# Small vectors as column-pair reductions, powers alone on GpSimd, and a new order of a vision block

**Profiler page.** The page is one execution under the profiler, slowest core; times in us unless marked ns, Lnnn a source line. Parts: engine busy times, 40 slices in busy tenths (PEclk is TensorE's granted clock), DMA queues, the critical chain, the costliest instruction groups (busy, mean ns, idle before and its releaser), DMA issues.

```text
span 212.9 us, 3801 instructions
## 1 busy us (share of the span) xinstructions
PE 191.1 (90%) x1396; PEld 143.7 (68%) x1396; DVE 165.8 (78%) x368; ACT 136.8 (64%) x216; POOL 125.5 (59%) x101
## 2 busy tenths in 40 slices
PE   7495999679999999999999299999799999999991
PEld 2393666447756667666876167799667997897990
DVE  3439886586987498899898897999999989826633
ACT  0578699916669979597858967960756354937400
POOL 4033209337149999999984999999888340301010
PEclk9858899999999999999999979999999999999998
DMA  6999999940000000000000000000002002000202
GB/s 213 295 279 271 322 396 168 199 94 3 0 3 0 0 0 3 0 2 3 0 2 2 0 3 0 0 3 0 3 0 77 3 0 75 3 0 0 79 0 75
DMA packets 15833, 13.71 MB, mean 64 GB/s; under 512 B 10132, under 2 KB 14632, under 8 KB 15816
## 3 DMA queue, kind: packets, MB, share of 16 engines
q1 hardware_dynamic: 15520, 13.42, 24.1%
q10 hardware_dynamic: 296, 0.06, 0.2%
HBM read 9.47 MB, written 1.61 MB: 52 GB/s over the span
## 4 chain that ended last, share of the span: by engine, by line
PE 64%; DVE 12%; SPq 6%; DMA 6%; ACT 6%; ACTq 2%; issue 2%; DVEq 0%
PE pair L1414 17%; PE pair L1543 11%; PE pair L1522 8%; PE pair L1357 7%; SPq L399 6%; DMA kvg<-n_L_attn_pos_phases_dram 4%; PE pair L1506 4%; PE pair L1533 4%; PE pair L1368 3%; PE pair L1374 3%; PE pair L1456 3%; DVE arena L1083 2%; DMA x_l<-arena 2%; DVE hnb L1133 1%; ACTq L582 1%
## 5 line engine op out<-in xcount | busy, mean ns | idle before, releaser
L1083 DVE TENSOR_TENSOR_SCAN arena<-inside,arena 128x784 f32<-128x784 f32 x16 | 36.3, 2268 | 0.0
L1543 PE MATMUL pair<-dnT,arena 128*98 128x256 f16 x256 | 29.9, 273 | 0.0
L1414 PE MATMUL pair<-x_h,aw_h 128*128 128x392 f16 x88 | 29.3, 333 | 0.0
L1357 PE MATMUL pair<-x_h,tokw_hl 128*128 128x392 f16 x96 | 26.4, 343 | 3.2 <-DMA x_l<-arena 3.2
L1414 PE MATMUL pair<-x_h,aw_l 128*128 128x392 f16 x88 | 29.3, 332 | 0.0
L1414 PE MATMUL pair<-x_l,aw_h 128*128 128x392 f16 x88 | 29.3, 332 | 0.0
L1543 PEld LDWEIGHTS pair<-dnT,arena 128*98 128x98 f16 x256 | 28.1, 124 | 0.5
L1522 PE MATMUL pair<-x_h,upT 128*128 128x392 f16 x64 | 21.1, 329 | 0.9 <-DVE aw_f L1170 0.9
L1522 PE MATMUL pair<-x_l,upT 128*128 128x392 f16 x64 | 21.1, 329 | 0.0
L766 ACT ACTIVATE pair<-pair 128x784 f32<-128x784 f32 x16 | 13.0, 813 | 12.0 <-PE pair L1522 12.0
L486 POOL TENSOR_TENSOR arena<-arena,table 128x784 f32<-128x784 f32 x8 | 16.3, 2033 | 2.9 <-DVE arena L1083 2.9
(11 more groups left out here) (189 smaller groups left out, 493.4 us busy)
## 6 DMA issues: line engine op xcount, KB each, us to landing
arena<-in_x_dram SPq DMA_DIRECT2D x6, 784.0 KB, 7.7
out_dram<-aw_f SPq DMA_DIRECT2D x8, 196.0 KB
up_f<-in_L_ffn_w_up_dram SPq DMA_DIRECT2D x1, 1024.0 KB, 11.3
dn_f<-in_L_ffn_w_down_dram SPq DMA_DIRECT2D x1, 1024.0 KB, 13.2
tokw_f<-in_L_tok_W_dram SPq DMA_DIRECT2D x1, 768.0 KB, 4.8
aw_f<-in_L_attn_Wg_dram SPq DMA_DIRECT2D x1, 512.0 KB, 8.3
aw_f<-in_L_attn_Wpv_dram SPq DMA_DIRECT2D x1, 256.0 KB, 8.1
aw_f<-in_L_attn_Wk_dram SPq DMA_DIRECT2D x1, 256.0 KB, 8.5
```

The lines of the kernel that those rows point to most:

```text
L1083: nc.vector.tensor_tensor_scan(m, inside[:, :], u, 0.0, ALU.mult, ALU.add).then_inc(done, 1)
L1357: ins = mm(EMBED_AT[g][:, m, 0:TG].rearrange("p (w r) -> p w r", w=SIDE), w[:, j * D + m * 128:j * D + (m + 1) * 128], v[:, j, :].rearrang ...
L1414: ins = mm(images(o), w[:, at:at + 128], v, start=(n == 0), stop=(n == total - 1))
L1543: ins = mm(tiles(DOWN_AT[g])[:, t, :], ghl[:, f, a, t * TT:(t + 1) * TT], dnT[:, f, :], start=(f == 0 and a == 0 and t % 2 == 0), stop=(f ...
```

**Starting point.**

| | us |
|---|---|
| time, median of 3 (lowest, highest) | 214.75 (214.28, 215.53) |
| the profiled execution, own time | 214.61 |
| the profiled execution, span | 212.9 |
| TensorE busy (PE, matmul) | 191.1 (90%) |
| VectorE busy (DVE) | 165.8 (78%) |
| ScalarE busy (ACT) | 136.8 (64%) |
| GpSimd busy (POOL) | 125.5 (59%) |

**Task.**

```python
h = patches(x) @ tok_W.T + tok_b                    # 32 images of 49 tokens, 768 pixels to 256
a = layernorm(h)                                     # over 256 features
pos_ret = cos(p) * cumsum(cos(p) * (a @ Wpv + bpv)) + sin(p) * cumsum(sin(p) * (a @ Wpv + bpv))
k = tanh(a @ Wk + bk) * pi
g = sigmoid(gelu(concat(a, shift1(a)) @ Wg1 + bg1) @ Wg2 + bg2)
v = (a @ Wkv + bkv) * g
kv_ret = (cos(k) * cumsum(cos(shift1(k)) * v) + sin(k) * cumsum(sin(shift1(k)) * v)) / sqrt(max(cumsum(g), 1))
w = softmax(gelu(a @ Wb1 + bb1) @ Wb2 + bb2)
z = w[0] * pos_ret + w[1] * kv_ret                   # both over sqrt(256)
h = h + a + (layernorm(z) * ln_g + ln_b) @ Wo + bo
y = layernorm(h)
# ternary_linear: x / rms(x) times weights in {-1, 0, 1}
h = h + ternary_linear(gelu(ternary_linear(y, w_up)), w_down)
```

**Patch.**

- The small vectors of 98 x 4 that were made by GpSimd products and sums are laid side by side in memory and made by VectorE's `tensor_reduce` over pairs of columns, by ADD or MULT. GpSimd keeps only the power of each.
- The output bias of groups 2 and 3 is added by VectorE to the transposed embedding while it is in PSUM; for groups 0 and 1 GpSimd still adds it to the residual.
- 15 matmuls on a tile of zeros, whose result nothing reads, stand in two places among the first pixel transposes (`keep_warm`), after the 11 that open the kernel.
- The sum that follows GpSimd's two products is a call of its own, and the products no longer wait for each other.
- The order of calls on every engine and nearly all PSUM places are new. The phase tables and the vector columns come after the pixel rests; group 0 is embedded beside group 1, group 3 ahead of group 2; the ternary weights are prepared later.

```diff
@@ GpSimd
             def pow_rstd(g):
                 pool.wait_ge(ve_done, g + 1)
-                chained(nc.gpsimd.tensor_tensor(rstd[:, g, :], ve[:, g, :], p_minus_half[:, :], ALU.pow))
-                nc.gpsimd.tensor_tensor(nmr[:, g, :], negm[:, g, :], rstd[:, g, :], ALU.mult).then_inc(nmr_done, 1)
+                nc.gpsimd.tensor_tensor(nr[:, g, :, 1], ve[:, g, :], p_minus_half[:, :], ALU.pow).then_inc(rstd_done, 1)
...
-                chained(nc.gpsimd.tensor_tensor(halves(m), halves(m), tab, ALU.mult))
-                if i == 1:
-                    nc.gpsimd.tensor_tensor(m_pc, m_pc, m_ps, ALU.add).then_inc(pos_ret_done, 1)
+                nc.gpsimd.tensor_tensor(halves(m), halves(m), tab, ALU.mult).then_inc(pos_multiplied, 1)
+
+            def pos_sum(g):
+                pool.wait_ge(pos_multiplied, 2 * g + 2)
+                nc.gpsimd.tensor_tensor(m_pc, m_pc, m_ps, ALU.add).then_inc(pos_ret_done, 1)
...
             def pow_gc(g):
                 pool.wait_ge(gc_done, g + 1)
-                chained(nc.gpsimd.tensor_tensor(gcr[:, g, :], gc[:, g, :], p_minus_half[:, :], ALU.pow))
-                pool.wait_ge(expo_done, g + 1)
-                nc.gpsimd.tensor_tensor(kvw[:, g, :], expo[:, g, 1, :], gcr[:, g, :], ALU.mult).then_inc(kvw_done, 1)
+                nc.gpsimd.tensor_tensor(expo[:, g, 2, :], gc[:, g, :], p_minus_half[:, :], ALU.pow).then_inc(gcr_done, 1)
 
             def pow_z(g):
-                pool.wait_ge(zmv_done, g + 1)
-                chained(nc.gpsimd.tensor_scalar(zve[:, g, :], zmv[:, g, :, 1], WSCALE * WSCALE, None, ALU.mult))
-                pool.wait_ge(denom2_done, g + 1)
-                chained(nc.gpsimd.tensor_tensor(zve[:, g, :], zve[:, g, :], denom2[:, g, :], ALU.add))
+                pool.wait_ge(zve_done, g + 1)
                 nc.gpsimd.tensor_tensor(zrs[:, g, :], zve[:, g, :], p_minus_half[:, :], ALU.pow).then_inc(zrs_done, 1)
 
             def pow_h2(g):
                 pool.wait_ge(hmv_done, g + 1)
-                chained(nc.gpsimd.tensor_scalar(hmv[:, g, :, 2], hmv[:, g, :, 1], RMS_EPS * RMS_EPS,
-                                                LN_EPS * RMS_EPS * RMS_EPS, ALU.mult, ALU.add))
                 nc.gpsimd.tensor_tensor(hsq[:, g, :, :], hmv[:, g, :, 1:3], p_half[:, :, :], ALU.pow).then_inc(hsq_done, 1)
@@ VectorE
+            def h_offsets(g):
+                dve.wait_ge(rstd_done, g + 1)
+                nc.vector.tensor_reduce(nmr[:, g, :], nr[:, g, :, :], mybir.AxisListType.X, ALU.mult).then_inc(nmr_done, 1)
+
+            def biased_h(g):
+                dve.wait_ge(x1T_done, g + 1)
+                dve.wait_ge(bias_done, 1)
+                chained(nc.vector.tensor_tensor(tiles(HT_AT[g]), tiles(HT_AT[g]),
+                                                bias_T[:, :].unsqueeze(1).broadcast_to([TT, NT, D]), ALU.add))
...
+            def blend_weights(g):
+                dve.wait_ge(gcr_done, g + 1)
+                dve.wait_ge(expo_done, g + 1)
+                nc.vector.tensor_reduce(kvw[:, g, :], expo[:, g, 1:3, :].rearrange("p c t -> p t c"), mybir.AxisListType.X,
+                                        ALU.mult).then_inc(kvw_done, 1)
...
+            def z_variances(g):
+                dve.wait_ge(zmv_done, g + 1)
+                dve.wait_ge(denom2_done, g + 1)
+                chained(nc.vector.tensor_reduce(zk[:, g, :, 0], zmv[:, g, :, 1:3], mybir.AxisListType.X, ALU.add))
+                nc.vector.tensor_reduce(zve[:, g, :], zk[:, g, :, :], mybir.AxisListType.X, ALU.mult).then_inc(zve_done, 1)
...
             def stats_h2(g):
                 dve.wait_ge(h2_done, g + 1)
-                stats(lambda t: res[g][:, t * D:(t + 1) * D], hmv[:, g]).then_inc(hmv_done, 1)
+                chained(stats(lambda t: res[g][:, t * D:(t + 1) * D], hmv[:, g]))
+                chained(nc.vector.tensor_reduce(hk[:, g, :, 0], hmv[:, g, :, 1:3], mybir.AxisListType.X, ALU.add))
+                nc.vector.tensor_reduce(hmv[:, g, :, 2], hk[:, g, :, :], mybir.AxisListType.X, ALU.mult).then_inc(hmv_done, 1)
 
             def h2_factors(g):
                 dve.wait_ge(hsq_done, g + 1)
                 chained(nc.vector.tensor_reduce(hd[:, g, :], hsq[:, g, :, :], mybir.AxisListType.X, ALU.add))
-                chained(nc.vector.reciprocal(hf[:, g, :], hd[:, g, :]))
-                nc.vector.scalar_tensor_tensor(out=hnb[:, g, :], in0=hmv[:, g, :, 0], scalar=-1.0, in1=hf[:, g, :],
-                                               op0=ALU.mult, op1=ALU.mult).then_inc(hf_done, 1)
+                chained(nc.vector.reciprocal(hmv[:, g, :, 1], hd[:, g, :]))
+                nc.vector.tensor_reduce(hnb[:, g, :], hmv[:, g, :, 0:2], mybir.AxisListType.X, ALU.mult,
+                                        negate=True).then_inc(hf_done, 1)
@@ TensorE
-            keep_warm(P01[:, 0, :], 11)
+            keep_warm(P67[:, 1, :], 11)
             token_weights(0)
             token_weights(1)
             token_weights(2)
+            keep_warm(P67[:, 1, :], 8)
             x_transposes(0, 0)
+            pe.wait_ge(tokw_done, 3)
             x_transposes(0, 1)
+            keep_warm(P67[:, 1, :], 7)
             x_transposes(0, 2)
             x_transposes(0, 3)
-            pe.wait_ge(x_rest, 2)
-            vector_columns()
             pe.wait_ge(x_rest, 4)
             x_transposes(0, 4)
-            pe.wait_ge(vec_done, 1)
+            embed(0, 0)
+            embed(0, 1)
+            pe.wait_ge(x_rest, 6)
+            x_transposes(0, 5)
+            embed(0, 2)
+            pe.wait_ge(x_rest, 8)
+            vector_columns()
+            pe.wait_ge(x_rest, 10)
             embed(1, 0)
             embed(1, 1)
...
```

More of the change, by code:

```diff
@@ L291, in vit_block_program @@
         denom2_done = sem("denom2_done")
+        zve_done = sem("zve_done")
+        gcr_done = sem("gcr_done")
+        pos_multiplied = sem("pos_multiplied")
         zmv_done = sem("zmv_done")
@@ L363, in vit_block_program @@
-        LOGIT_AT = (P01[:, 0, :], P01[:, 0, :], P01[:, 1, :], P23[:, 0, :])
-        UP_AT = ((P01, P45, P01, P23), (P01, P67, P45, P67), (P45, P01, P23, P67), (P01, P67, P23, P01))
+        BIASED_BY_POOL = (0, 1,)
+        TOKW_AT = (P45[:, 0, :], P67[:, 0, :], P23[:, 0, :])
+        VEC_AT = P67[:, 0, :]
+        TABLE_AT = P45[:, 0, :]
+        BIAS_AT = P67
+        THR_AT = (P67[:, 1, :], P01[:, 0, :])
+        TERN_AT = (P01[:, 1, :], P67[:, 1, :], P67[:, 1, :], P67[:, 0, :])
+        X_AT = (P01, P23, P45, P67, P23, P45)
@@ new lines, in vit_block_program @@
+        EMBED_AT = (P01, P23, P67, P23)
+        HT_AT = (P45, P01, P45, P01)
+        X1_AT = (P45, P67, P23, P67)
+        G1_AT = (P01, P23, P23, P01)
+        KEY_AT = (P01, P45, P01, P23)
+        PV_AT = (P45, P23, P23, P01)
+        KV_AT = (P01, P45, P67, P67)
+        POS_AT = (P67, P23, P01, P23)
+        KVT_AT = (P45, P67, P67, P67)
+        Z_AT = (P45, P23, P01, P01)
+        WO_AT = (P23, P01, P01, P01)
+        X2_AT = (P23, P67, P45, P01)
+        GRAM_AT = (P01, P45, P23, P23)
@@ L367, in vit_block_program @@
+        DOWN_AT = (P45, P23, P45, P01)
+        BH_AT = (P45[:, 0, :], P45[:, 0, :], P01[:, 0, :], P45[:, 1, :])
+        GATE_AT = (P45[:, 1, :], P45[:, 1, :], P01[:, 1, :], P45[:, 1, :])
+        LOGIT_AT = (P67[:, 0, :], P01[:, 0, :], P45[:, 0, :], P23[:, 0, :])
+        UP_AT = ((P23, P45, P67, P01), (P67, P23, P45, P67), (P45, P23, P01, P67), (P01, P23, P67, P45))
         block = ctx.enter_context(nc.Block())
@@ L525, in _ @@
             weight_rests(1)
+            pow_rstd(0)
+            pow_rstd(1)
             weight_rests(2)
-            pow_rstd(0)
+            bias_res(0)
             weight_rests(3)
-            bias_res(0)
-            pow_rstd(1)
             bias_res(1)
+            pos_products(0, 0)
+            pos_products(0, 1)
             pow_rstd(2)
-            pos_products(0, 0)
-            bias_res(2)
-            pos_products(0, 1)
+            pos_sum(0)
             shifted_key_terms(0, 0)
+            pow_rstd(3)
             shifted_key_terms(0, 1)
@@ L540, in _ @@
             kv_products(0, 1)
-            pow_rstd(3)
+            pos_products(1, 0)
+            kv_sum(0)
+            pos_products(1, 1)
+            pos_sum(1)
             shifted_key_terms(1, 0)
-            pos_products(1, 0)
             shifted_key_terms(1, 1)
+            pow_gc(1)
+            kv_products(1, 0)
             pow_z(0)
-            kv_products(1, 0)
-            pos_products(1, 1)
             kv_products(1, 1)
-            bias_res(3)
-            pow_h2(0)
[L551 to L555, removed]
+            kv_sum(1)
+            pos_products(2, 0)
+            shifted_key_terms(2, 0)
+            pos_products(2, 1)
+            shifted_key_terms(2, 1)
+            pow_h2(0)
+            pos_sum(2)
+            pow_gc(2)
             pow_z(1)
             kv_products(2, 0)
-            pow_gc(2)
             kv_products(2, 1)
             pos_products(3, 0)
```

(309 more changed lines are left out.)

181 lines of the change are left out of this document (57 added, 124 removed).

**Forecast.** TensorE, busy 191.1 of 212.9 us, bounds the kernel. Start 1 to 2 us, middle gap from about 5.3 to perhaps 3, small waits 1 or less, new waits taking back about 1: 4 us less, 210.8 us, range 206 to 216.

**After the run.** New time over old: 0.9652, so faster.

The kernel after takes 207.18 us (median of 4, 207.06 to 207.75) against 214.61 us before (median of 4), a ratio of 0.9652 with a 95% interval of 0.9617 to 0.9688: about 7.5 us less. Spans of the profiled executions: 212.9 us before, 205.4 us after.

What follows compares the result with a forecast made beforehand.

Steps and rivals of the forecast that it cites:

- The term for the middle of the kernel: TensorE's middle gap, waiting for ScalarE's second normalisation, with its cold restart: from about 5.3 us to perhaps 3.
- TensorE bounds the kernel: Whole kernel: TensorE's work is not reduced, so only idle time, about 21.8 us, and time at the lower clock can go.
- The middle gap with its cold restart: TensorE's 3.7 us wait for ScalarE's second normalisation and the low clock after it: from about 5.3 us to perhaps 3.
- The start: Start of the kernel: idle matmuls and phase work put behind the pixel work give 1 to 2 us.
- The cap that the forecast named: Start: the transposing DMAs keep the second half of the embedding waiting, which caps the gain of 1 to 2 us.
- GpSimd is relieved by some 17 us: GpSimd gives up some 17 of 125.5 us, freeing blend and normalisation factors earlier, at 100 to 160 us.
- The added work on VectorE: VectorE takes two PSUM additions of about 1.2 us and short column reductions; its net load grows by 2 to 4 us.
- The small waits at 142 to 160 us: TensorE's small waits between 142 and 160 us give 1 us or less.
- new ones: New waits from the new order take back about 1 us.
- The other side, 217 us: VectorE's added work at 130 to 170 us delays TensorE, new PSUM order opens gaps: 217 us; slower has chance 0.17.

**Why the prediction was right, and what in it was off.**

The forecast was 210.8 us, 206 to 216; measured were 207.18 us. The direction and the range held; the gain of 7.5 us was forecast as 4. The term for the middle of the kernel had the right sign, but not the way by which it was won, so it is in part luck that the sum came out inside the range.

The main cause: the new order of calls keeps TensorE fed through the 3.7 us gap at 119 us, and it can do so because the new division of labour (fewer small products and bias additions on GpSimd) has GpSimd's results ready and holds VectorE's scans up less. After 50 us only the two together pay. With the new division alone, in the old order, the kernel took 216.9 us; with the new order and the old division 214.0 us; with both 207.2 us, against 214.4 us before. About 4.8 us of the gain come after 50 us and hang on this pair; about 2.7 us are won in the first 50 us by the new order. The kernel with the old division in the new order had these 2.7 us too, and gave them back between 100 and 140 us: TensorE was idle there for 6.3 us against 1.5 us, and the lower clock cost some 2.6 us more. Which of the many moved calls and PSUM places matter within the order was not run apart; that the filled gap is what counts is read from the traces.

- *TensorE bounds the kernel, and only idle time and low clock can be won.* It held: idle time fell from 21.8 to 14.3 us, and what the low clock cost from about 5.5 to 1.3 us. That the busy time is 191.1 us in both is chance, as 3.6 us of it after the change are the added idle matmuls.
- *The middle gap with its cold restart shrinks from 5.3 to about 3 us.* This term was mis-sized, and it is the largest miss. The gap went whole: waits of 0.3 and 0.2 us and a granted clock of 1.00 in 122 to 126 us, where it had been 0.57. From 100 to 140 us the idle time fell from 4.3 to 1.5 us and the low clock's 1.5 us went: 4.3 us, where 2.3 were forecast. The step took the gap for a delay that gets shorter. It was a hole in TensorE's own order: ScalarE's result (the first group's second normalisation), for which it had waited, comes no earlier (122.8 us against 122.2 us), and other work stands in its place.
- *The start gives 1 to 2 us, through the idle matmuls and the phase work put behind the pixels.* It gave about 2.7 us, and not through the idle matmuls: without them the new kernel took 206.3 us (interval of the ratio to before 0.957 to 0.968), and with them alone the old one took 213.9 us, not distinguishable from before. They raise the clock at the start (from 0.90 to 0.97 in the first 50 us of the old kernel), but work behind them waits for loads; with them alone TensorE was some 1.3 us further at 50 us and lost as much again to a lower clock in 120 to 140 us (0.83 against 0.91). The cap that the forecast named is there: TensorE waits 2.0 us for the transposing DMAs at 37 us, and the clock is 0.50 from 38 to 40 us. That the phase work gave the start's gain was seen in the traces (VectorE stood 3.65 us for the phases' load and made its first pixel rest at 17.1 us before, 11.8 us after), but was not run by itself, so this part of the cause is argued and not shown.
- *GpSimd is relieved by some 17 us and frees the blend and normalisation factors.* It fell by 12.6 us, since operations that stay got longer beside VectorE's scans (the power of the blend's variance went from 1022 to 1727 ns, the products with the position table from 2033 to 2367 ns). The relief was needed: the small products given back cost 3.6 us, two bias additions 4.5 us. What it freed was also another thing than forecast: the third group's positional sum, which TensorE's transposes in the former gap need, ended at 119.4 us, and at 124.7 us with both loads back. TensorE waited 1.6 us for it then. It waited longer, 2.6 us, for a result of VectorE behind a scan that GpSimd's products stretched from 2.50 to 4.99 us; the forecast had no term for such meetings of the two engines.
- *The added work on VectorE costs 2 to 4 us of its time.* Alone it did: 165.8 to 169.6 us, and the kernel was slower. In the new order VectorE was busy for 165.3 us: its 16 scans took 2083 ns in the mean instead of 2268 ns, 3.0 us in all. With either half of GpSimd's load back in the new order they took 2297 and 2433 ns, so it is the lighter GpSimd that shortens them.
- *The small waits at 142 to 160 us give 1 us or less, new ones take 1 us.* From 140 to 160 us the idle time of 2.1 us went to nothing, twice what was forecast; from 50 to 100 us it grew from 0.4 to 2.2 us, more than forecast.
- *The other side, 217 us, if VectorE's added work lands where it releases TensorE.* Something like it happened in the kernel with the new division alone: 216.9 us, with a wait of 1.7 us for VectorE at 162 us (0.9 us before) and the middle gap ending 1.6 us later. In the new order with the new division neither wait is there.

**What to carry to other kernels.**

A gap of the bounding engine in a fixed order can be filled by other work as well as be shortened; then ask which engine must deliver what is put there, and whether it is free. A load moved between engines can be worth nothing, or less, until the order uses the earlier result (here 216.9 us alone, 207.2 us with the order, 214.4 us before), so measure order and division in all four combinations. Idle matmuls that keep the clock up gained nothing here (206.3 us without them, 207.2 us with them): what followed them waited for loads and not for TensorE.

**What was not expected of the hardware.**

A product or sum of 98 x 4 elements on GpSimd takes 0.20 us, or 1.7 us if a scan on VectorE is under way; and the scan waits in its turn. GpSimd in the kernel with the old division in the new order:

```profile
100.35 1.70 POOL L501 TENSOR_TENSOR arena<-arena,key_c 128x784 f32<-128x784 f32 x1
102.02 1.70 POOL L519 TENSOR_SCALAR zve<-zmv 98x4 f32<-98x4 f32 x1
103.81 0.20 POOL L521 TENSOR_TENSOR zve<-zve,denom 98x4 f32<-98x4 f32 x1
```

VectorE in the same kernel:

```profile
100.35 3.35 DVE L1117 TENSOR_TENSOR_SCAN arena<-inside,arena 128x784 f32<-128x784 f32 x1
103.62 2.19 DVE L1079 SCALAR_TENSOR_TENSOR arena<-pair,vec_s,table 128x392 f32<-128x392 f32 x4
```

The scan and the 1.70 us product start together at 100.35 us. The scan, 1.78 us at 124.69 us in the same trace, takes 3.35 us and ends at 103.7 us; the small product issued at 102.02 us ends with it, and the next small sum, with no scan under way, takes 0.20 us. The Trainium skill, page "SBUF — State Buffer", section "Who interferes with whom", says that a VectorE instruction with two SBUF inputs contends with a GpSimd instruction that reads SBUF. The same section calls such contention an exclusive lock, and says of VectorE's 2-port modes that whoever issues first has the shared ports for the whole instruction. The trace agrees, for a scan with two SBUF inputs: 3.35 us is about 1.70 and 1.78 us one after the other. So a small operation on GpSimd is priced by what VectorE runs beside it: the power of 98 x 4 elements took 1.02 us at 104.09 us and 2.51 us at 97.86 us in this trace.
